# LayerNorm statistics taken in the stage before, one set for a double norm, and another timetable for the many-head attention

**Profile.** The page is one execution under the profiler, slowest core; times in us unless marked ns, Lnnn a source line. Parts: engine busy times, 40 slices in busy tenths (PEclk is TensorE's granted clock), DMA queues, the critical chain, the costliest instruction groups (busy, mean ns, idle before and its releaser), DMA issues. The chain is left out here.

```text
span 2779.9 us, 74607 instructions
## 1 busy us (share of the span) xinstructions
PE 2510.7 (90%) x31118; PEld 1699.1 (61%) x31148; DVE 1863.2 (67%) x6280; ACT 1412.5 (51%) x2644; POOL 431.9 (16%) x304
## 2 busy tenths in 40 slices
PE   7997845897999999999999999999977999899865
PEld 5775744455777556666666666666644554667544
DVE  5554423676211478888888888888957888475676
ACT  3442313565333345555555555555548995344452
POOL 1000022441000100000000000000002992065410
PEclk9998967998999989999999999999958999999988
DMA  7980052000000100000010000000001220298000
GB/s 237 329 304 19 16 155 45 10 3 19 8 23 16 45 26 26 26 26 26 26 36 29 26 26 26 26 26 26 2 10 50 104 94 16 91 339 267 9 2 16
DMA packets 73376, 181.15 MB, mean 65 GB/s; under 512 B 12130, under 2 KB 39717, under 8 KB 73008
## 3 DMA queue, kind: packets, MB, share of 16 engines
q1 hardware_dynamic: 72016, 174.52, 19.2%
q0 software_dynamic: 1024, 1.85, 0.2%
HBM read 145.80 MB, written 30.79 MB: 64 GB/s over the span
## 5 line engine op out<-in xcount | busy, mean ns | idle before, releaser
L3328 DVE CUSTOM_DVE_ANT_0 L_xattn_junk<-L_xattn_ps_mx,L_xattn_shift 128x512 f32<-128x512 f32 (+1 forms) x1024 | 544.6, 569 | 140.3 <-issue 140.0
L3399 ACT ACTIVATE L_xattn_pT<-L_xattn_ps_st 128x512 f32<-128x512 f32 x768 | 416.9, 595 | 352.7 <-PE L_xattn_ps_st L3156 231.3
L3171 PE MATMUL L_xattn_ps_mx<-L_xattn_kT,L_xattn_qb 32*128 32x512 f32 (+1 forms) x2048 | 514.3, 555 | 1.2 <-DVE L_xattn_tops L3328 1.2
L3156 PE MATMUL L_xattn_ps_st<-L_xattn_qb,L_xattn_kT 32*128 32x256 f32 (+1 forms) x3328 | 471.8, 383 | 0.0
L3366 DVE TENSOR_TENSOR L_xattn_pT<-L_xattn_pT,L_xattn_capT 128x1024 f32<-128x1024 f32 (+1 forms) x325 | 362.0, 1114 | 18.3 <-ACT L_xattn_pT L3399 15.9
L3156 PEld LDWEIGHTS L_xattn_ps_st<-L_xattn_qb,L_xattn_kT 32*128 32x128 f32 (+1 forms) x3328 | 341.5, 185 | 6.9
L3221 PE MATMUL L_xattn_ps_pv<-L_xattn_pT,L_xattn_v 128*17 128x128 f32 x6656 | 267.0, 280 | 0.0
L3221 PEld LDWEIGHTS L_xattn_ps_pv<-L_xattn_pT,L_xattn_v 128*17 128x17 f32 x6656 | 150.8, 98 | 144.2 <-issue 114.2
L3171 PEld LDWEIGHTS L_xattn_ps_mx<-L_xattn_kT,L_xattn_qb 32*128 32x128 f32 x2048 | 169.6, 185 | 32.0 <-DVE L_xattn_tops L3328 27.1
L3183 PE MATMUL L_xattn_ps_st<-L_xattn_less,L_xattn_ones_b 3*128 3x512 bf16 x768 | 187.9, 391 | 0.4 <-ACT L_xattn_pT L3399 0.4
L3094 POOL TENSOR_TENSOR L_xattn_qb<-ln_sq,L_xattn_four 128x256 f32<-128x256 f32 x32 | 20.5, 643 | 995.0 <-PE L_xattn_ps_st L3156 989.3
(11 more groups left out here) (618 smaller groups left out, 4856.0 us busy)
## 6 DMA issues: line engine op xcount, KB each, us to landing
L_xattn_ctx<-in_ctx SPq DMA_DIRECT2D x64, 768.0 KB
context_turned<-L_xattn_ctxT SPq DMA_DIRECT2D x32, 800.5 KB, 9.3
L_xattn_ctxT<-context_turned SPq DMA_DIRECT2D x32, 800.5 KB, 4.5
L_xattn_rest<-context_turned SPq DMA_DIRECT2D x32, 544.5 KB, 9.3
L_attn_cc<-scratch_rows SPq DMA_DIRECT2D x32, 512.0 KB, 3.5
L_xattn_out_keys<-scratch_q SPq DMA_DIRECT2D x32, 200.1 KB, 9.9
L_ffn_w<-in_L_ffn_w SPq DMA_DIRECT2D x4, 1024.0 KB, 10.4
L_ffn_w<-in_L_ffn_W SPq DMA_DIRECT2D x16, 256.0 KB, 3.1
```

What stands on the lines that cost most here:

```text
L3156: last = nc.tensor.matmul(st[0:chunk[j], w % 3, 256 * c2:256 * c2 + 256], kT[n % 3][r:r + 32, P * j:P * j + chunk[j]], qb[n % 3][r:r + 32, ...
L3171: last = nc.tensor.matmul(mx[:, w % 3, to:to + width], qb[n % 3][32 * g:32 * g + 32, 2 * (p % 2):2 * (p % 2) + 2, :].rearrange("p h q -> p ...
L3328: last = nc.vector.tensor_tensor_reduce(out=junk[:, w % 3, to:to + width], in0=mx[:, w % 3, to:to + width], in1=shift[:, k0:k0 + width], s ...
L3399: nc.scalar.activation(pT[b % HELD][:, :, gi, :], st[:, w % 3, :].rearrange("p (c k) -> p c k", c=2), ACT.Exp)\
```

**Starting point.**

| what | value |
|---|---|
| time, median of 3 runs | 2779.66 us (2774.67 to 2781.98) |
| profiled execution: its own time, its span | 2781.68 us, 2779.9 us |
| mean granted clock of TensorE | 0.943 |
| busy: TensorE, VectorE, ScalarE, GpSimd | 90%, 67%, 51%, 16% |
| granted clock from 970 to 1000 us (many-head stage, lead bundles) | 0.66 |
| granted clock from 1200 to 2000 us (its steady rounds), TensorE busy | 1.00, 795.0 us of 800 |
| granted clock from 225 to 235 us (norm of L0_attn) | 0.50 |

**Reference program.**

```python
def _layernorm(x, axis=-1, eps=1e-05):
    m = jnp.mean(x, axis=axis, keepdims=True)
    v = jnp.var(x, axis=axis, keepdims=True)
    return (x - m) / jnp.sqrt(v + eps)
...
    x = x + _L0_xattn_ref(_layernorm(x, axis=-1), ctx_1024, mask_BxS2_ik0, ...)
    x = x + _L0_attn_ref(_layernorm(x, axis=-1), ...)   # residual = its input; h = _ln(x, ln1_g, ln1_b); ...; later _ln(x2, ln3_g, ln3_b)
    x = x + _L0_ffn_ref(_layernorm(x, axis=-1), ...)    # 16 experts, capacity S / E
    x = x + _L1_xattn_ref(ctx_1024, _layernorm(x, axis=-1), L1_xattn_Wq)
    x = x + _L1_attn_ref(_layernorm(x, axis=-1), ...)
    x = x + _L1_ffn_ref(_layernorm(x, axis=-1), ...)    # 8 experts, all computed for all tokens
    x = x + _L2_xattn_ref(_layernorm(x, axis=-1), ctx_1024, ctx_1024, mask_1x1xSxS2_bk1, ...)
    x = x + _L2_attn_ref(_layernorm(x, axis=-1), ...)   # xn = norm(x) * ln_w + ln_b; selective scan; ... + residual
    x = x + _L2_ffn_ref(_layernorm(x, axis=-1), ...)
    x = x + _L3_xattn_ref(_layernorm(x, axis=-1), ctx_1024, ctx_1024, ...)
    x = x + _L3_attn_ref(_layernorm(x, axis=-1), ...)
    x = x + _L3_ffn_ref(_layernorm(x, axis=-1), ...)

def _L2_xattn_ref(query, key, value, mask, W_q, W_k, W_v, W_o):   # query 32x64x128; key, value 32x1601x128
    Q = _split(query @ W_q.T)        # 16 heads of 8
    K = _split(key @ W_k.T)
    V = _split(value @ W_v.T)
    scores = jnp.einsum('bhqd,bhkd->bhqk', Q, K) / jnp.sqrt(jnp.float32(D_K))
    scores = jnp.where(mask, -jnp.inf, scores)
    attn_w = jax.nn.softmax(scores, axis=-1)
    attn_w = jnp.nan_to_num(attn_w, nan=0.0)
    out = jnp.einsum('bhqk,bhkd->bhqd', attn_w, V)
    merged = out.transpose(0, 2, 1, 3).reshape(B, Sq, D_MODEL)
    return merged @ W_o.T
```

**Modification.** Every stage now leaves the statistics of x (`c.mean_var`) behind it: when a tile or group of x is final, VectorE takes and aggregates its statistics (`measure`, `aggregate`), and ScalarE's last instruction of the stage is a square root of one column (`table_ahead`). A stage's norm begins with one square root over all 16 columns, one reciprocal, one shift; VectorE then normalises 11 tiles and ScalarE 5. TensorE makes 14 transposes of the identity before the first group alone. The norm inside L0_attn (of x2) keeps the old form. For the double norms, the standard deviation of both together is sqrt((1 + eps) var + eps squared), so the twice normalised tiles are made from x at once; the once normalised ones, needed for the residual, are made on ScalarE beside the scan (L0_attn) or folded into GpSimd's residual (L2_attn). In the many-head stage LEAD is 16, K, V and finishing units have other slots, VectorE caps after the finishing unit instead of before it, the bundles masked on TensorE are others (four of 14 as before), and TensorE makes transposes of the identity that nobody reads in the empty lead bundles (2 each) and in the last 15 bundles (3 each).

```diff
+        self.eps_twice = self.sb("eps_twice", [P, 1])
...
-    def __init__(self, c, tag="ln", x=None, xn=None, xnT=None, gain=None, bias=None, turned=True, of=None):
+    def __init__(self, c, tag="ln", x=None, xn=None, xnT=None, gain=None, bias=None, turned=True, measured=True, twice=False):
         self.x, self.xn = (c.x, c.xn) if x is None else (x, xn)
         self.xnT = c.xnT if xnT is None else xnT
-        self.tag, self.gain, self.bias, self.turned, self.of = tag, gain, bias, turned, of
-        name = lambda n: f"{tag}_{n}"
-        self.V = [name(n) for n in LN_STEPS_V + ["T2"] * turned]
-        self.A = [name(n) for n in LN_STEPS_A if turned or n[0] != "T"]
-        self.P = [name(f"PT{i}") for i in range(4 if turned else 0)]
+        self.tag, self.gain, self.bias, self.turned, self.measured, self.twice = tag, gain, bias, turned, measured, twice
+        self.V = [f"{tag}_{n}" for n in (READY_V if measured else LN_STEPS_V) + ["T2"] * turned]
+        self.A = [f"{tag}_{n}" for n in (READY_A if measured else LN_STEPS_A) if turned or n[0] != "T"]
+        self.P = [f"{tag}_PT{i}" for i in range(4 if turned else 0)]
...
+READY_V = ["rstd", "shift", "xn0", "xn1", "xn2", "xn3"]
+READY_A = ["std", "xn0", "xn1", "xn2", "T0", "xn3", "T1", "T3"]
+LN_V = ["ln_" + n for n in READY_V + ["T2"]]
+LN_A = ["ln_" + n for n in READY_A]
 LN_P = ["ln_PT0", "ln_PT1", "ln_PT2", "ln_PT3"]
+VECTOR_TILES = ((0, 1, 2), (4, 5, 6), (8, 9, 10), (12, 13))
+SCALAR_TILES = ((3,), (7,), (11,), (14, 15))
+
+
+def measure(c, dve, *tiles):
+
+
+    for t in tiles:
+        last = c.nc.vector.bn_stats(c.stats[:, t, :], c.x[:, t, :])
+    c.measures += 1
+    last.then_inc(c.measured, 1)
+
+
+def aggregate(c, dve, *tiles):
+
+
+    dve.wait_ge(c.measured, c.measures)
+    for t in tiles:
+        last = c.nc.vector.bn_aggr(c.mean_var[:, t, :], c.stats[:, t, :])
+    c.measures += 1
+    last.then_inc(c.measured, 1)
+
+
+def table_ahead(c):
+
+
+    c.nc.scalar.activation(c.ahead[:, :], c.eps[:, :], ACT.Sqrt)
...
-        if n.of:
-            dve.wait_ge(*V.at(f"{n.of}_xn{i}"))
-            dve.wait_ge(*A.at(f"{n.of}_xn{i}"))
         for j in range(4 * i, 4 * i + 4):
             last = nc.vector.bn_stats(c.stats[:, j, :], n.x[:, j, :])
         last.then_inc(V.did(f"{g}_stats{i}"), 1)
@@ -174,25 +201,32 @@
             last = nc.vector.bn_aggr(c.mean_var[:, j, :], c.stats[:, j, :])
         last.then_inc(V.did(f"{g}_aggregate{i}"), 1)

-    def normalised(i):
-        at = slice(4 * i, 4 * i + 4)
+    def factors(at, i):
         dve.wait_ge(*A.at(f"{g}_std{i}"))
         nc.vector.reciprocal(c.rstd[:, at], c.std[:, at]).then_inc(V.did(f"{g}_rstd{i}"), 1)
         dve.wait_ge(*V.at(f"{g}_rstd{i}"))
         nc.vector.scalar_tensor_tensor(out=c.shift[:, at], in0=c.mean_var[:, at, 0], scalar=-1.0, in1=c.rstd[:, at],
                                        op0=ALU.mult, op1=ALU.mult).then_inc(V.did(f"{g}_shift{i}"), 1)
-        for j in (4 * i, 4 * i + 1):
+
+    def normalised(i, tiles):
+        for j in tiles:
             last = nc.vector.tensor_scalar(n.xn[:, j, :], n.x[:, j, :], c.mean_var[:, j, 0:1], c.rstd[:, j:j + 1],
                                            ALU.subtract, ALU.mult)
         last.then_inc(V.did(f"{g}_xn{i}"), 1)
         if f"xn{i}" in between:
             between[f"xn{i}"]()

-    measured(0)
-    for i in range(4):
-        if i < 3:
-            measured(i + 1)
-        normalised(i)
+    if n.measured:
+        factors(slice(0, NT), "")
+        for i in range(4):
+            normalised(i, VECTOR_TILES[i])
+    else:
+        measured(0)
+        for i in range(4):
+            if i < 3:
+                measured(i + 1)
+            factors(slice(4 * i, 4 * i + 4), i)
+            normalised(i, (4 * i, 4 * i + 1))
...
-    if g == "ln":
-
-        nc.scalar.activation(c.ahead[:, :], c.eps[:, :], ACT.Sqrt)
+    if n.measured:
+        nc.scalar.activation(c.std[:, :], c.mean_var[:, :, 1], ACT.Sqrt, bias=(c.eps_twice if n.twice else c.eps)[:, 0:1],
+                             scale=1.0 + EPS if n.twice else 1.0).then_inc(A.did(f"{g}_std"), 1)
+        for i in range(3):
+            normalised(i, SCALAR_TILES[i])
+        copied(0)
+        normalised(3, SCALAR_TILES[3])
+        copied(1)
+        copied(3)
+        return
...
             pe.wait_ge(*A.at(f"{g}_T{i - 2}"))
-        if i < 3:
-
-            for _ in range(8):
+        if i == 0 if n.measured else i < 3:
+
+            for _ in range(14 if n.measured else 8):
...
+            nc.vector.memset(c.eps_twice[:, :], EPS * EPS)
             nc.vector.memset(c.eps[:, :], EPS).then_inc(eps_set, 1)
-            dve.wait_ge(eps_set, 1)
+            dve.wait_ge(loaded, 32)
+            measure(c, dve, *range(NT))
+            aggregate(c, dve, *range(NT))
+
+        @block.scalar
+        def _(act):
+            act.wait_ge(eps_set, 1)
+            table_ahead(c)

...
-        n1 = Norm(c, turned=False)
-        n2 = Norm(c, "in", c.xn, h, hT, cols[:, 0:1], cols[:, 1:2], of="ln")
-        n3 = Norm(c, "ff", x2, h, hT, cols[:, 2:3], cols[:, 3:4])
+        once_std, once_rstd, once_shift = (s.sb(f"once_{n}", [P, NT]) for n in ("std", "rstd", "shift"))
+        n2 = Norm(c, "in", c.x, h, hT, cols[:, 0:1], cols[:, 1:2], twice=True)
+        n3 = Norm(c, "ff", x2, h, hT, cols[:, 2:3], cols[:, 3:4], measured=False)
...
-            ln_vector(c, dve, V, A, PE, tp, n1)
             dve.wait_ge(gains, 32)
             ln_vector(c, dve, V, A, PE, tp, n2)
+            dve.wait_ge(*A.at("once_std"))
+            nc.vector.reciprocal(once_rstd[:, :], once_std[:, :]).then_inc(V.did("once_rstd"), 1)
+            dve.wait_ge(*V.at("once_rstd"))
+            nc.vector.scalar_tensor_tensor(out=once_shift[:, :], in0=c.mean_var[:, :, 0], scalar=-1.0, in1=once_rstd[:, :],
+                                           op0=ALU.mult, op1=ALU.mult).then_inc(V.did("once_shift"), 1)
...
+            act.wait_ge(*V.at("once_shift"))
+            for t in range(NT):
+                last = nc.scalar.activation(c.xn[:, t, :], c.x[:, t, :], ACT.Identity, bias=once_shift[:, t:t + 1], scale=once_rstd[:, t:t + 1])
+            last.then_inc(A.did("once"), 1)
...
+                if n > BLOCKS - 4:
+                    dve.wait_ge(*V.at(f"x{n - 1}"))
+                    measure(c, dve, *range(4 * i - 4, 4 * i))
+                    aggregate(c, dve, *range(4 * i - 4, 4 * i))
+            dve.wait_ge(*V.at(f"x{BLOCKS - 1}"))
+            measure(c, dve, *range(12, 16))
+            aggregate(c, dve, *range(12, 16))
...
-                    at = slice(4 * (k - N - 5), 4 * (k - N - 5) + 4)
-                    nc.gpsimd.tensor_tensor(c.x[:, at, :], c.x[:, at, :], c.xn[:, at, :], ALU.add).then_inc(G.did(f"res{k - N - 5}"), 1)
+                    pool.wait_ge(*V.at("once_more"))
+                    for t in range(4 * (k - N - 5), 4 * (k - N - 5) + 4):
+                        last = nc.gpsimd.tensor_scalar(c.x[:, t, :], c.x[:, t, :], once_std[:, t:t + 1], once_shift[:, t:t + 1],
+                                                       ALU.mult, ALU.add)
+                    last.then_inc(G.did(f"res{k - N - 5}"), 1)
...
+                if i > 1:
+                    dve.wait_ge(*V.at(f"x{i - 2}"))
+                    measure(c, dve, *range(4 * i - 8, 4 * i - 4))
+                    aggregate(c, dve, *range(4 * i - 8, 4 * i - 4))
             finished(3)
+            dve.wait_ge(*V.at("x3"))
+            measure(c, dve, *range(8, 16))
+            aggregate(c, dve, *range(8, 16))
...
     ROUND = 14
-    LEAD = 18
+    LEAD = 16
     HELD = 7
-    FIRST, LAST = -LEAD, ROUND * (B - 1) + ROUND + 10
+    FIRST, LAST = -LEAD, ROUND * B + 8
     BUNDLES = ROUND * B
-    AHEAD = -LEAD - ROUND
-    PREPARED = {0: ("K", 0), 2: ("V", 0), 4: ("K", 1), 6: ("V", 1), 9: ("K", 2), 11: ("V", 2), 13: ("K", 3), 17: ("V", 3)}
-    FIRST_VALUES = {-17: 0, -15: 1, -13: 2, -11: 3}
-    CAP_TURNED = -12
-    ON_TENSOR = (1, 4, 8, 11)
+    PREPARED = {-20: ("K", 0), -18: ("K", 1), -15: ("K", 2), -13: ("V", 0), -12: ("K", 3), -11: ("V", 1), -8: ("V", 2), -3: ("V", 3)}
+    FINISHED = {-2: "M", 19: "E1", 21: "E2", 23: "E3"}
+    LAST_FINISHED = {-2: "M", 18: "E1", 19: "E2", 20: "E3"}
+    CAP_TURNED = -9
+    ON_TENSOR = (0, 4, 7, 11)
...
-            for n in range(1, B):
-                i = b - ROUND * n - AHEAD
-                if i in PREPARED:
-                    kind, m = PREPARED[i]
+            for n in range(B):
+                kind, m = PREPARED.get(b - ROUND * n, (None, 0))
+                if kind == "V" or kind == "K" and n:
                     return kind, n, m
-            return ("V", 0, FIRST_VALUES[b]) if b in FIRST_VALUES else None
+            return None
...
-            for kind, at in (("M", -3), ("E1", 18), ("E2", 20), ("E3", 22)):
-                n, off = divmod(b - at, ROUND)
-                if off == 0 and 0 <= n < B:
+            for n in range(B):
```

(93 more changed lines are left out.)

51 lines of the change are left out of this document (41 added, 10 removed).

**Estimate beforehand.** TensorE was taken to wait for the norm at each stage start, and the many-head steady rounds to be bound. Gains of 22 + 22 + 14 + 6 = 64 us gave 2716 us, range 2692 to 2742.

**After the run.** The changed kernel takes 2765.39 us (median of 16 runs, 2754.36 to 2772.33) against 2772.72 for the kernel before beside it (16 runs, 2768.47 to 2790.0): the medians differ by 7.3 us. The forecast was 2716 us, 64 us less. The direction holds; the time lies outside the range.

What follows compares the result with a forecast made beforehand.

Steps and rivals of the forecast that it cites:

- 22 from nine single norms: Starts of stages with a single norm: about 2.5 us gained for each of nine, 22 us.
- 22 from two double ones: Starts of the two stages with double norms: about 11 us gained for each, 22 us.
- 14 from a full clock in the many-head tail: End of the many-head stage: if dummy transposes hold the clock, 12 bundles gain some 1.2 us each, 14 us.
- 6 from the shorter lead: Many-head stage's lead: two fewer bundles at about 2 us and a better clock there give 6 us.
- what is taken off the wait at a stage's start comes off the stage: Every stage start: TensorE has nothing to do until the norm is there, so shorter norms were counted as gain, 22 + 22 us.
- some 4.2 us are left for either kind of norm: Stage starts: only the factors, about 0.8 us, and 11 VectorE tiles at about 0.3 us each remain, some 4.2 us.
- The first norm: The kernel's very first norm: gains nothing, since x has to be loaded either way.
- mostly 1.2 us: End of the stage before: added statistics of one to eight tiles cost 0.3 to 2.4 us, mostly 1.2.
- the second copy for the residual lies beside the scans: Double-norm scan stages: the second copy, needed for the residual, lies beside the scans; no separate size was given.
- the new timetable gives the steady rounds nothing: Many-head steady rounds: they keep their TensorE work, so the new timetable was given no gain.
- the rest of the statistics fell into VectorE's slack: Statistics other than those added at stage ends: they fall into VectorE's slack; no separate size was given.

**Why the forecast missed, and what the time went to.**

The forecast was 64 us less: 22 from nine single norms, 22 from two double ones, 14 from a full clock in the many-head tail, 6 from the shorter lead. Measured were 7 us less by the medians and 11 by the ratio (0.9959, interval 0.9945 to 0.9973); the two traces differ by 13.6.

**The main cause of the small gain is that most of the time taken off the norms did not come off the stages.** From stage start to last turned tile eleven norms got 47 us shorter together, 45.9 of it outside the many-head stage, but all stages outside that one, the start block included, became only 10.1 us shorter in the trace of the change (1640.9 to 1630.8 us). Between the two lie 15.6 us of longer stage ends, 4.4 us in the start block and 15.7 us lost inside the stages. Two more traces with the new norms, one with the old timetable and one with more dummies, read 1622.3 and 1626.3, with 9.2 and 12.6 us lost inside the stages; one with the old norms read 1640.9 again. So the norms and statistics are worth 10 to 19 us there, where the forecast had 41.5 (its 44 without the many-head stage's own 2.5).

The step that failed first is thus that what is taken off the wait at a stage's start comes off the stage. The added statistics at the ends are not what the forecast missed: of 3.9 us (8.1 to 4.2) for each of eight single norms and 13.7 for each of two double ones, 58.6 us, it kept 41.5 and so left 17.1 for the ends outside the many-head stage, where they cost 15.6. The shortfall of 31.4 us is 12.7 at the norms (45.9 instead of 58.6), 15.7 inside the stages, for which it had nothing, and 4.4 in the start block, for which it had nothing either, less 1.5 at the ends. Piece by piece:

- *Waits that the old norms hid.* That some 4.2 us are left for either kind of norm held where nothing else comes last: in L2_attn it is 4.4 from square root to last normalised tile. But there the square root waits 6.3 us for a transfer of constants, and from stage start the double norm gives 6.2 us instead of 13.7. In L1_xattn the stretch stayed at 16.0 us: TensorE waits for weights in it. In L0_attn, whose constants are there in time, it gave 10.2. The first norm, for which the forecast had nothing, gave 3.3.
- *Start block and stage ends.* The statistics of the first stage, bare in the start block, cost 4.4 us against 3.3 us gained at its norm. The ten ends grew from 2.8 to 19.0 us together, that of the many-head stage with them. One by one they were not the mostly 1.2 us (0.87 + 0.38) of the forecast: the loops take the statistics of a group only after adding the next, so in five of the ends two groups stand behind the last addition (2.6 us), and at the end of L2_attn, whose additions come back to back, two more groups stand between the additions and hold them up, 1.4 us more (counted here as lost inside the stage). With the statistics behind the loops made twice the ends grew to 28.7, the whole of the added work. The time of that run (2762.37 us, 2758.32 to 2783.25) was too scattered to price it: its median is not above the changed kernel's 2765.39.
- *Inside the stages.* Of the 15.7 us, 6.4 are L2_attn's, 2.8 L0_xattn's and 2.6 L3_xattn's; no other stage has more than 1.5. L2_attn became 2.6 us longer though its norm is 6.2 shorter, and the trace closes that sum: 3.0 us are lost ahead of the scan, 2.0 in it, 1.4 among the last additions and 2.4 to the statistics behind them, 8.8 in all, 2.6 more than 6.2. From stage start to GpSimd's first scan product it gains only 3.1 us: the first projections behind the shorter norm run at a granted clock of 0.59, where they had 1.00 before. That is not fixed by the short norm: in the trace with six dummies in each empty lead bundle the same projections, behind the same norm, ran at 1.00, this stretch gained 6.7 us, and the stage took 254.17 us instead of 258.31. GpSimd's own work from there to its last product lasts 176.6 us instead of 174.6, since the residual now costs it 1.76 us a group instead of 1.28, and GpSimd does not idle where the residual stands. From there to the next stage it is 3.7 us more. The windows of these projections: the kernel after, then the kernel with six dummies, then the kernel before:

```profile
2067.00:2074.50 7.50, 7.50 (x11) 3.17 (x12) 3.53 (x9) 0.09 (x1) 0.00 (x0) 0.59 0.00 0
```

```profile
2049.00:2056.50 7.50, 7.50 (x18) 3.23 (x17) 6.63 (x10) 2.38 (x5) 0.00 (x0) 1.00 0.01 2
```

```profile
2082.00:2088.00 6.00, 5.09 (x15) 2.49 (x16) 3.60 (x7) 0.78 (x1) 0.00 (x0) 1.00 0.00 0
```

  That the second copy for the residual lies beside the scans was the forecast's step; that it lies on the engine that sets the pace at that point was missed. In L3_xattn 3.7 us of norm came to 0.25: its DMA engines are full (share 1.02) over most of the next 60 us with either norm, and the clock fell in it (0.96 instead of 0.99). Which of the two took the gain was not tried. In L0_xattn the gain is smaller than what the stage moves from trace to trace: with the old norms it read 211.2 us, and three traces of the new norms read 210.6, 211.5 and 214.7, the longest at the lowest clock (0.95).

**The tail came near the forecast.** The step was that dummy transposes hold the clock and 12 bundles gain some 1.2 us each: the clock stayed at 1.00, and the last round fell from 37.04 to 25.25 us, 11.8 of the 14 forecast, with the old norms too (25.34). The new timetable without its tail dummies was not run, so the share of the dummies alone is not shown; with the old timetable and no dummies the last round took 37.08.

**The lead went the wrong way.** That two fewer lead bundles and a better clock there give 6 us is the second failed step: the stretch from first row maximum to first exponential grew from 41.65 to 49.80 us, for all that it had 16 bundles instead of 18. The forecast took from the old kernel's 0.66 that the clock was bad there and that two dummies could only help. It did not read what stood in its first 25 us, where the clock was 1.00: a key- or value-projection unit in each of the first eight bundles, most of which the new timetable moved away. TensorE's records fell from 132 to 53 matmuls in the first ten microseconds, and the granted clock fell to its lower level, 1.2 GHz, for nearly all of the 49.8 us. With the old timetable under the new norms the lead took 42.96 us, at full clock in its first 20; with the new timetable over the old norms it took 48.59, at half clock behind the first ten. With six dummies instead of two in each of the seven empty lead bundles the clock stayed at 1.00, the lead took 31.30 us, and the kernel 2748.42 us against 2782.05 for the kernel before beside it, ratio 0.9891 [0.9853, 0.9928]. So what a full clock gives was sized about rightly for the tail, and the lead had 18 us to give for 28 more transposes. The Trainium skill, "TensorE: Matmul & The Clock Gate", section "Part 1: The HAM clock gate", says that "the default state is throttled, and activity releases the throttle". By that rule, the trace agrees: the lead that held more matmuls is the one at full clock.

**That the new timetable gives the steady rounds nothing was nearly right as a sum, out of two parts.** The timetable by itself gained 0.08 us a round (33.062 to 32.979). The statistics, placed ahead of the capping in the new order, cost 0.18 a round (33.158), 5.4 us over 30 rounds; placed behind it, as with the old timetable, they cost 0.01. In this stage, then, the rest of the statistics fell into VectorE's slack only where they did not stand ahead of what the value products wait for. That their place makes the difference is read from the timeline and was not tried by moving them alone.

The account of the miss, in us, between 64 and the traces' 13.6: the norms and their statistics outside the many-head stage fell short by 31.4 (41.5 less 10.1), the lead by 14.2 (6 and 8.15), the tail by 2.2, the steady rounds by 2.9, the many-head stage's norm by 1.2 (1.3 instead of 2.5), and the stretch between first exponential and first round's values gave 1.4 that nobody had forecast: 50.5 in all, against 50.4. What is left open: where the 15.7 us inside the stages went, but for L2_attn's 6.4, how much of L3_xattn's lost gain is its clock and how much its transfers, and how much of the spread between traces of the same norms (1622 to 1631 us) is the clock's. The price of the ends rests on the traces, where nothing but the statistics stands between a last addition and the next stage; the times do not confirm it.

**What to carry to other kernels.**

Time taken off the start of a stage need not come off the stage: here 10 to 19 us of 46 did, outside the many-head stage. Work moved to the end of the stage before costs its full time where it stands bare: take the statistics of each group right after its own addition, put them behind whatever another engine waits for, and price what stands behind the last addition where the additions come back to back. Before shortening a wait, look for what comes last once it is gone: a transfer, weights, or a lower granted clock for the first work behind it. When a timetable moves units away from a stretch, count the matmuls there before and after, since here a lead at half clock read as fully busy.

**What the runs showed that was not expected.**

- In the many-head lead TensorE reads 10.00 us busy of 10 with 47 to 61 matmuls at a clock of 0.50 to 0.60, and with 132 at 1.00. Its busy time does not show the thin stretch; the count and the granted clock do.
- More TensorE work made the many-head stage faster: 28 more transposes, 18.7 us less.
- VectorE's 11 normalisations take 2.90 us in most stages, but 5.83 in the many-head stage and 9.19 in L0_xattn, in each of which GpSimd works beside them (three fills of 4.89 us together, one conversion of 6.83 us). The timeline of the many-head norm in the kernel after, VectorE then GpSimd:

```profile
924.33 5.83 DVE L213 TENSOR_SCALAR xn<-x,ln_mean_var,ln_rstd 128x128 f32<-128x128 f32 x11
```

```profile
923.78 4.89 POOL L3218 MEMSET L_xattn_v<- 128x1768 f32 x3
```

  In L0_xattn nearly all of it is one instruction. Of the eleven normalisations the shortest takes 339 ns, the median 342 and the longest 6817, and GpSimd's conversion beside them takes 6.83 us. VectorE's line by its tile (count, then shortest, median and longest in ns), then GpSimd:

```profile
L213 DVE TENSOR_SCALAR xn<-x,ln_mean_var,ln_rstd x11: 339/342/6817, 13.0 to 20.8; 128x128 f32<-128x128 f32 x11
```

```profile
15.23 6.83 POOL L486 TENSOR_SCALAR L_xattn_key_out<-L_xattn_mask 32x1536 bf16<-32x1536 int32 x1 [14.79 <-DMA L_xattn_mask<-in_mask_keys]
```

  That GpSimd holds VectorE up is argued from these times, and was not tried by moving its work. The Trainium skill, "SBUF — State Buffer", section "SBUF: two separate sides", calls the port pair that the two engines share "an exclusive lock, not a bandwidth split", which the instruction that starts first keeps to its end. By that rule the trace agrees: L0_xattn's conversion starts at 15.23 and ends at 22.06, and VectorE's long normalisation starts at 15.33 and ends at 22.15.
- One kernel's time moves with the clock it is granted over the whole execution: the changed kernel read 2754.36 us at a mean clock of 0.949 and 2764 to 2772 at 0.944. Over 16 runs that spread is wider than the effect of the whole change.
